# A layer norm between two attention stages, split in two halves and spread over the slots of both

## The diff under test

The norm of batches 0 and 1 moves into the last slots of `cross_attention` (mean in slot COUNT, variance in slot COUNT + 1, the result after the last slot), which now has COUNT + 3 slots instead of COUNT + 7. The last set's normalization, the projection and residual of batch 3, and the norm of batches 2 and 3 move into steps 0 and 1 of `local_layers`. Some buffers and semaphores move to where both stages see them. Cut to its core:

```diff
 (build)
-        layer_norm(nc, g, 1, g["Z"], g["X"])
 (cross_attention)
-    SLOTS = COUNT + 7
+    ln, SLOTS, FIRST = g["ln"], COUNT + 3, slice(0, 2 * T)
 (TensorE, in a slot, ahead of the projections)
+            if n == COUNT:
+                pe.wait_ge(s["mx01"], COUNT)
+                pe.wait_ge(s["res"], 2)
+                nc.tensor.matmul(ps[0][:, :], g["ones"][:, :], Z[:, FIRST], start=True, stop=True).then_inc(ln["mean"], 1)
+            if n == COUNT + 1:
+                pe.wait_ge(ln["squared"], B + 1)
+                nc.tensor.matmul(ps[1][:, :], g["ones"][:, :], q[1][:, :], start=True, stop=True).then_inc(ln["var"], 1)
-        for n in range(SLOTS - 1):
+        for n in range(SLOTS):
 (VectorE)
+            if n == COUNT + 1:
+                dve.wait_ge(ln["mean"], B + 1)
+                nc.vector.tensor_tensor(q[0][:, :], Z[:, FIRST], ps[0][:, :], ALU.subtract).then_inc(ln["centred"], 1)
...
+        dve.wait_ge(ln["rstd"], B + 1)
+        nc.vector.tensor_tensor(X[:, FIRST], q[0][:, :], q[1][:, :], ALU.mult).then_inc(ln["normed"], 1)
 (ScalarE, after the second exponential of the slot)
+            if n == COUNT + 1:
+                act.wait_ge(ln["centred"], B + 1)
+                nc.scalar.activation(q[1][:, :], q[0][:, :], ACT.Square).then_inc(ln["squared"], 1)
+            if n == COUNT + 2:
+                act.wait_ge(ln["var"], B + 1)
+                nc.scalar.activation(q[1][:, :], ps[1][:, :], ACT.Ln, bias=g["eps"][:, 0:1]).then_inc(ln["logvar"], 1)
+                act.wait_ge(ln["logvar"], B + 1)
+                nc.scalar.activation(q[1][:, :], q[1][:, :], ACT.Exp, scale=-0.5).then_inc(ln["rstd"], 1)
 (local_layers; live(0) and not live(PAIRS) is step 0, live(PAIRS) and not live(2 * PAIRS) is step 1)
+    late_rows, SETS = slice(2 * T, 4 * T), B * XH // HG // 2
+    left = [a[:, 1:3, :].rearrange("p n t -> p (n t)") for a in (av, gt)]
 (TensorE)
+            if live(0) and not live(PAIRS) and p == 3:
+                pe.wait_ge(xs_["yn"], SETS)
+                for i in range(2):
+                    o = nc.tensor.matmul(ps[5][:, 0:T], xa["wp"][:, i, :], xa["y"][i][:, :], start=(i == 0), stop=(i == 1))
+                o.then_inc(xs_["wps"], 1)
+            if live(0) and not live(PAIRS) and p == 5:
+                pe.wait_ge(xs_["res"], B)
+                nc.tensor.matmul(ps[6][:, :], g["ones"][:, :], X[:, late_rows], start=True, stop=True).then_inc(ln["mean"], 1)
+            if live(0) and not live(PAIRS) and p == 7:
+                pe.wait_ge(ln["squared"], LNS)
+                nc.tensor.matmul(ps[6][:, :], g["ones"][:, :], left[1], start=True, stop=True).then_inc(ln["var"], 1)
 (VectorE)
-        nc.vector.tensor_copy(X[:, :], X0[:, :]).then_inc(s["x0"], 1)
+        nc.vector.tensor_copy(X[:, early], X0[:, early]).then_inc(s["x0"], 1)
+            if live(0) and not live(PAIRS) and p == 4:
+                dve.wait_ge(xs_["wps"], B)
+                nc.vector.scalar_tensor_tensor(X[:, piece[1]], ps[5][:, 0:T], xa["vec"][:, 4:5], X0[:, piece[1]], ALU.add, ALU.add).then_inc(xs_["res"], 1)
+            if live(0) and not live(PAIRS) and p == 6:
+                dve.wait_ge(ln["mean"], LNS)
+                nc.vector.tensor_tensor(left[0], X[:, late_rows], ps[6][:, :], ALU.subtract).then_inc(ln["centred"], 1)
+            if live(PAIRS) and not live(2 * PAIRS) and p == 1:
+                dve.wait_ge(ln["rstd"], LNS)
+                nc.vector.tensor_tensor(X0[:, late_rows], left[0], left[1], ALU.mult).then_inc(ln["normed"], 1)
+            if live(PAIRS) and not live(2 * PAIRS) and p == 2:
+                dve.wait_ge(ln["normed"], LNS)
+                nc.vector.tensor_copy(X[:, late_rows], X0[:, late_rows]).then_inc(s["x0"], 1)
 (GpSimd)
+                elif live(PAIRS):
+                    pool.wait_ge(s["x0"], 2)
...
+                if p == 1 and not live(PAIRS):
+                    pool.wait_ge(xs_["rc"], SETS)
+                    a7 = xa["Y"][(SETS - 1) % 2]
+                    nc.gpsimd.tensor_tensor(a7[:, :], a7[:, :], xa["sums"][(SETS - 1) % 2][:, :], ALU.mult).then_inc(xs_["ym"], 1)
+                    pool.wait_ge(xs_["ym"], SETS)
+                    nc.gpsimd.tensor_tensor(xa["y"][(SETS - 1) % 2][:, :].rearrange("p (t c) -> p t c", t=TILES), token_order(a7[:, :])[:, 0, ::-1, :],
+                                            token_order(a7[:, :])[:, 1, ::-1, :], ALU.add).then_inc(xs_["yn"], 1)
 (ScalarE)
+            if p == 1 and not live(PAIRS):
+                m = (SETS - 1) % 2
+                act.wait_ge(xs_[f"sums{m}"], 64 * (SETS // 2))
+                nc.scalar.activation(xa["sums"][m][:, :], xa["sums"][m][:, :], ACT.Ln).then_inc(xs_["rln"], 1)
+                act.wait_ge(xs_["rln"], SETS)
+                nc.scalar.activation(xa["sums"][m][:, :], xa["sums"][m][:, :], ACT.Exp, scale=-1.0).then_inc(xs_["rc"], 1)
+            if live(0) and not live(PAIRS) and p == 6:
+                act.wait_ge(ln["centred"], LNS)
+                nc.scalar.activation(left[1], left[0], ACT.Square).then_inc(ln["squared"], 1)
+            if live(PAIRS) and not live(2 * PAIRS) and p == 0:
+                act.wait_ge(ln["var"], LNS)
+                nc.scalar.activation(left[1], ps[6][:, :], ACT.Ln, bias=eps[:, 0:1]).then_inc(ln["logvar"], 1)
+                act.wait_ge(ln["logvar"], LNS)
+                nc.scalar.activation(left[1], left[1], ACT.Exp, scale=-0.5).then_inc(ln["rstd"], 1)
```

More of the change, by code:

```diff
@@ L443, in cross_attention_inputs @@
              (ctxT[:, :], "ctxT"), (hm[:, :], "xa_hm"), (causal[:, :], "xa_causal"))
-    return {"wts": wts, "cw": cw, "vec": vec, "vb": vb, "ctxT": ctxT, "hm": hm, "causal": causal, "loads": loads, "in": g["sem"]("xa_in")}
+    Y, sums = ([sb(f"{n}{i}", [P, 2 * T]) for i in range(2)] for n in ("Y", "sums"))
+    y = [sb(f"y{i}", [P, T]) for i in range(2)]
+    wp = sb("wp", [P, 2, P])
+    s = {n: g["sem"](f"xa_{n}") for n in ("sums0", "sums1", "rln", "rc", "ym", "yn", "wps", "res")}
+    return {"wts": wts, "cw": cw, "vec": vec, "vb": vb, "ctxT": ctxT, "hm": hm, "causal": causal, "loads": loads, "in": g["sem"]("xa_in"),
+            "Y": Y, "sums": sums, "y": y, "wp": wp, "s": s}
 def cross_attention(nc, g, scope):
@@ L482, in cross_attention @@
     Vc = [sb(f"Vc{i}", [P, TILES, XH, XPAD]) for i in range(2)]
-    Y = [sb(f"Y{i}", [P, 2 * T]) for i in range(2)]
-    sums = [sb(f"sums{i}", [P, 2 * T]) for i in range(2)]
-    y = [sb(f"y{i}", [P, T]) for i in range(2)]
+    Y, sums, y, wp = (xa[n] for n in ("Y", "sums", "y", "wp"))
     Wq, Wk, Wcq, Wv = (wts[:, i * P:(i + 1) * P] for i in range(4))
-    wp = sb("wp", [P, 2, P])
     rows_of = sb("rows_of", [P, 3, GROUPS])
@@ L496, in cross_attention @@
     tokens = lambda b, i: slice(b * T + i * P, b * T + (i + 1) * P)
-    names = ["zero", "rows", "kps", "qps", "vps", "s01", "s23", "st01", "st23", "tr", "pv", "wps", "kcev", "kev", "qev", "kz",
-             "ex01", "ex23", "oev", "mx01", "mx23", "qa", "vev", "rln", "rc", "res", "qs", "ym", "yn", "sums0", "sums1"]
-    s = {n: sem(f"xa_{n}") for n in names}
+    names = ["zero", "rows", "kps", "qps", "vps", "s01", "s23", "st01", "st23", "tr", "pv", "kcev", "kev", "qev", "kz",
+             "ex01", "ex23", "oev", "mx01", "mx23", "qa", "vev", "qs"]
+    s = {n: sem(f"xa_{n}") for n in names} | xa["s"]
     block = scope.enter_context(nc.Block())
-    SLOTS = COUNT + 7
+    ln, SLOTS, FIRST = g["ln"], COUNT + 3, slice(0, 2 * T)
     NIN = 16 * len(xa["loads"])
@@ L717, in slot @@
             u, b = n % GROUPS, n // GROUPS
-            if u == 2 and 2 <= b < B + 2:
+            if n == COUNT + 1:
+                dve.wait_ge(ln["mean"], B + 1)
+                nc.vector.tensor_tensor(q[0][:, :], Z[:, FIRST], ps[0][:, :], ALU.subtract).then_inc(ln["centred"], 1)
+            if u == 2 and b >= 2:
                 dve.wait_ge(s["wps"], b - 1)
@@ L961, in local_layers @@
     half = [slice(h * LD, (h + 1) * LD) for h in range(2)]
-    ln, LNS = g["ln"], 2 * B
+    ln, LNS = g["ln"], B + 2
     early, piece = slice(0, 2 * T), [slice(2 * T, 3 * T), slice(3 * T, 4 * T)]
     lane = [slice(0, T), slice(T, 2 * T)]
+    xa, xs_ = g["xa"], g["xa"]["s"]
+    late_rows, SETS = slice(2 * T, 4 * T), B * XH // HG // 2
+    left = [a[:, 1:3, :].rearrange("p n t -> p (n t)") for a in (av, gt)]
+    token_order = lambda a: a.rearrange("p (k t c) -> p k t c", k=2, t=TILES)
     ends = [(t2[0], lane[0], qk[0]), (t2[0], lane[1], qk[0]), (t2[1], lane[0], qk[1])]
@@ L1179, in slot @@
             if not live(0) and p == 5:
-                pe.wait_ge(s["x0"], 2)
+                pe.wait_ge(s["x0"], 3)
                 nc.tensor.matmul(ps[4][:, :], g["ones"][:, :], X[:, early], start=True, stop=True).then_inc(ln["mean"], 1)
```

## The computation

```python
x = _layernorm(x + time_mix(x))
x = _layernorm(x + cross_attention(x, ctx))   # the second layer norm: the one that is split
x = _layernorm(x + local_layers(x))

# cross_attention: 16 heads of 8 channels; causal attention and attention to 64 context rows
att  = where(causal, heads(x @ Wq + bq) @ heads(x @ Wk + bk).T * D ** -0.5, -inf)
y    = softmax(att) @ heads(x @ Wv + bv)
attc = heads(x @ Wcq + bcq) @ heads(ctx @ Wck + bck).T * D ** -0.5
y    = y + softmax(attc) @ heads(ctx @ Wcv + bcv)
out  = y @ Wp + bp

# local_layers: 6 layers, each on all 4 batches
x = local_attention(shift_tokens(x), ...) @ Wo + x    # 16 heads of 64, windows of 32 tokens
x = feed_forward(shift_tokens(x), ...) + x
```

## Where the time went without the edit

| what | value |
|---|---|
| time, median of 3 runs | 1098.97 us (1098.37 to 1102.26) |
| the profiled execution | 1102.83 us, its span 1101.0 us |
| TensorE (PE) busy | 1027.2 us, 93% of the span |
| VectorE (DVE) busy | 861.3 us, 78% |
| ScalarE (ACT) busy | 749.9 us, 68% |
| GpSimd (POOL) busy | 604.8 us, 55% |
| the chain that ended last | 74% of the span on PE, 2% on DVE, 1% on ACT |

### Profiler output for the unedited kernel

The page is one execution under the profiler, slowest core; times in us unless marked ns, Lnnn a source line. Parts: engine busy times, 40 slices in busy tenths (PEclk is TensorE's granted clock), DMA queues, the critical chain, the costliest instruction groups (busy, mean ns, idle before and its releaser), DMA issues.

```text
span 1101.0 us, 46261 instructions
## 1 busy us (share of the span) xinstructions
PE 1027.2 (93%) x18742; PEld 863.3 (78%) x18742; DVE 861.3 (78%) x1973; ACT 749.9 (68%) x1719; POOL 604.8 (55%) x589
## 2 busy tenths in 40 slices
PE   6666999948999999999999999999999999999986
PEld 2554777637888888888888888888888888888873
DVE  5875555427998888888888888888888888888863
ACT  2213365536778777887778877788787887878864
POOL 3213335116666666666666666666666666666630
PEclk9887799978999999999999999999999999999998
DMA  3003000014444443444434444344443444444320
GB/s 107 1 1 107 4 12 12 16 27 122 111 116 122 128 108 104 117 120 124 111 103 115 119 124 114 102 113 119 124 114 105 110 119 124 114 108 107 91 63 20
DMA packets 156485, 101.24 MB, mean 92 GB/s; under 512 B 13904, under 2 KB 154064, under 8 KB 156432
## 3 DMA queue, kind: packets, MB, share of 16 engines
q1 hardware_dynamic: 156432, 100.48, 34.3%
HBM read 70.56 MB, written 25.82 MB: 88 GB/s over the span
## 4 chain that ended last, share of the span: by engine, by line
PE 74%; DVE 2%; ACT 1%; issue 0%; POOL 0%; DVEq 0%; ACTq 0%; POOLq 0%
PE psum L1085 15%; PE psum L1090 8%; PE psum L1142 7%; PE psum L1124 7%; PE psum L1114 7%; PE psum L1133 6%; PE psum L1151 4%; PE psum L1145 4%; PE psum L1134 4%; PE psum L1177 3%; PE psum L1178 3%; PE psum L1165 3%; PE psum L1107 2%; PE psum L1160 1%; PE psum L1157 1%
## 5 line engine op out<-in xcount | busy, mean ns | idle before, releaser
L1358 POOL TENSOR_TENSOR la_qk<-la_qk,la_rn 128x512 f32<-128x512 f32 x192 | 200.2, 1043 | 215.2 <-ACT la_rn L1467 213.4
L1348 POOL TENSOR_TENSOR la_qk<-la_t 128x512 f32<-128x512 f32 x192 | 244.8, 1275 | 44.1 <-DVE la_t L1258 41.1
L1085 PE MATMUL psum<-la_Wqkv,la_xs 128*128 128x256 f32 x768 | 200.3, 384 | 8.7 <-DVE la_xs L1228 4.5
L1257 DVE TENSOR_TENSOR la_t<-psum,la_tab 128x512 f32<-128x512 f32 x192 | 132.7, 691 | 44.0 <-PE psum L1085 38.0
L1085 PEld LDWEIGHTS psum<-la_Wqkv,la_xs 128*128 128x128 f32 x768 | 140.3, 191 | 27.4 <-issue 10.3
L1266 DVE TENSOR_REDUCE la_sf<-la_sq 128x8 f32<-128x512 f32 x192 | 130.4, 679 | 19.7 <-ACT la_sq L1402 17.8
L1402 ACT ACTIVATE la_sq<-psum 128x512 f32<-128x512 f32 x192 | 114.3, 595 | 32.6 <-DVE la_t L1258 26.5
L1380 ACT COPY la_V<-psum 128x256 f32<-128x256 f32 x192 | 71.4, 372 | 91.8 <-PE psum L1090 89.7
L1258 DVE TENSOR_TENSOR la_t<-psum,la_tab 128x512 f32<-128x512 f32 x192 | 130.7, 681 | 0.0
L1090 PEld LDWEIGHTS psum<-la_Wqkv,la_xs 128*128 128x128 f32 x768 | 117.4, 193 | 10.3
L1090 PE MATMUL psum<-la_Wqkv,la_xs 128*128 128x128 f32 x768 | 118.0, 277 | 0.0
(11 more groups left out here) (248 smaller groups left out, 2114.0 us busy)
## 6 DMA issues: line engine op xcount, KB each, us to landing
la_VW<-la_VD SPq DMA_DIRECT2D x384, 128.0 KB, 2.8
la_VD<-la_V SPq DMA_DIRECT2D x96, 256.0 KB, 2.1
la_Wqkv<-in_la_wqkv SPq DMA_DIRECT2D x48, 192.0 KB, 2.8
la_Wo<-in_la_wo SPq DMA_DIRECT2D x48, 64.0 KB, 2.4
la_W<-in_la_w SPq DMA_DIRECT2D x6, 341.0 KB, 3.1
la_xf<-Z SPq DMA_DIRECT2D x23, 64.0 KB, 1.9
la_xf<-Z SPq DMA_DIRECT2D x23, 63.8 KB, 2.0
la_W<-in_la_w SPq DMA_DIRECT2D x6, 192.0 KB, 2.7
```

Of the source, the lines that this page charges most:

```text
L1085: o = nc.tensor.matmul(ps[0][:, i * 2 * P:(i + 1) * 2 * P], xs[:, i * P:(i + 1) * P], Wqkv[:, p, 0:2 * P], start=True, stop=True)
L1257: nc.vector.tensor_tensor(t1[a][:, :], ps[0][:, :], tab[:, bass.ds(j // B * 2 * HALF, HALF)], ALU.mult).then_inc(s["t1"], 1)
L1348: nc.gpsimd.tensor_tensor(swap(qk[p % 4]), swap(t1[a]), swap(t2[a])[:, :, ::-1, :], ALU.add).then_inc(s["rot"], 1)
L1358: nc.gpsimd.tensor_tensor(heads(qk[p % 4][:, :]), heads(qk[p % 4][:, :]), bc(rn[a][:, :], LD), ALU.mult).then_inc(s["qk"], 1)
```

## Timing with the edit

Run time went down by 1.4%.

The kernel with the change took 1085.53 us (median of 4 runs, 1083.75 to 1092.43), beside 1100.62 us for the kernel before (4 runs, 1098.37 to 1103.10). The ratio is 0.9857, 95% interval 0.9816 to 0.9899. The profiled execution after took 1086.27 us, its span 1084.5 us.

The account below looks back on a forecast made before the run. Around the change it took one chain of small operations, with nothing overlapping, to bound the kernel. First local projection 14.4 us earlier, 3 us given back: 1087.5 us, 8 times in 10 between 1083.5 and 1092.

Parts of the forecast that it names:

- The gap: Between last attention product and first local projection: 21.0 us before, some 4.2 us staying after the change.
- each issue: Four transfer issues on SyncE in the gap: about 0.46 us each, as eight took 3.70.
- the end of the block: In the gap before the next stage: about 0.3 us that stays.
- Half of the copy of X: In the gap before the first local projection: about 0.42 us that stays.
- The attention's delay: Attention slots 16 and 17: mean adds about 0.45 us, waiting for a Square and a 512-wide product about 1.8.
- What is given back: Steps 0 and 1 of the local layers: added work costs 3 us, clock left as it was.
- the sum: Whole kernel: first local projection 14.4 us earlier, then 3 us given back.
- The other side: Local layers' loop: rhythm 0.7 us longer in each of 21 steps, about 15 us more, 1102 us; slower: chance 0.03.

Follow-up runs that it names:

- the early half: Against the kernel before, only batches 0 and 1 are normed in the last attention slots; the rest stays serial between the stages: 1097.70 us, ratio 0.9988.

## Afterwards

### Why the prediction was right

The prediction was 1087.5 us, faster, and 1085.53 was measured.

**The main cause.** Cross-attention ended in a serial chain in which TensorE waited: from the last attention product to the first local projection it was 21.03 us, with four transfers, two activations, two GpSimd operations, a projection, a residual and a whole norm one after another. The change leaves 5.36 us. Between two VectorE operations that enclose the change, the profiled executions took 87.96 us before and 74.68 after, 13.28 less. With the last projection put back behind the last attention slot and the norm still split, the gap was 12.45 us and the stretch 83.51 us; so 4.45 us come with the norm and 8.83 with the projection's chain, of which 7.09 are the gap and 1.74 a lower clock in the first step of the local layers. Timed as a whole, that kernel is faster than before by 2 to 10 us (1097.47 us beside 1099.99, ratio 0.9944, 0.9910 to 0.9978), which holds the 4.45.

**The gap.** The prediction let 4.2 us remain; 5.36 did. The transfers were mis-sized: it took 0.46 us for each issue from weight loads on the same queue, but the four that turn the sums took 2.40 us, 0.60 each:

```profile
223.52 2.40 SPq L527 DMA_DIRECT2D xa_sums<-xa_Y  x4
226.57 3.70 SPq L1053 DMA_DIRECT2D la_Wo<-in_la_wo  x8
```

The next stage began 0.65 us behind the last issue, where the prediction had 0.3 for the end of the block. From the end of the Y copy (223.49) to the first instruction of the next stage (226.57) it is 3.08 us, not 2.1. Half of the copy of X costs 0.57 us, where the prediction had 0.42, half of the 0.84 of the whole.

**The attention's delay.** The attention now ends later, by 2.25 us as predicted and 2.35 as measured, and by the way that was named: TensorE waits for a Square behind an exponential and then does a 512-wide product ahead of the projection. For that reason the early half by itself gained nothing: with it alone the kernel took 1097.70 us beside 1099.99, ratio 0.9988 (0.9956 to 1.0020).

**What is given back.** Here the estimate failed in size and in one of its parts. It counted 3 us for the work in steps 0 and 1 and left the clock as it was. With that work left out, step 0, the first batch of the first local layer, took 27.83 us, with it 29.24: it costs 1.4 us. Most of that lies in the two slots with the norm's products, which took 3.95 and 4.71 us in place of 3.21 and 4.14. The rest fits beside other work: the late projection, 1.03 us of TensorE, made its slot 0.13 us longer, and ScalarE's logarithm and exponential for the last set, 1.24 us, one slot 0.24. The clock gave about as much in return. Before, the first three slots of step 0 had TensorE at the low level in whole or in part (1.48, 2.05 and 2.05 us for a slot's first four products); after, only the first had (2.05, then 1.10). With TensorE kept busy through the gap of the old kernel, the same step took 27.83 us in place of 29.15. So 1.4 us paid and 1.3 returned leave 55.82 us before and 55.86 after from the first local projection to the second of the enclosing operations, and the net gain is 13.3 us, not the 11.4 of the sum.

**The clock as a cause.** The mean granted clock rose from 0.968 to 0.976, 8.7 us if a full clock's time were counted for it, and it is not the main reason. Ten products whose results nobody reads, added to the old kernel, took the low clock out of the chain and of all but the first slot of step 0. That gave 4.07 us between the enclosing operations and nothing that the times show (ratio 0.9990, 0.9956 to 1.0024). Part of that is inside the change's 13.28: its norm and its last projection no longer run at the low clock between the stages. Against the old kernel with TensorE kept busy, the change still shortens the stretch by 9.21 us (83.89 to 74.68). The Trainium skill, "TensorE: Matmul & The Clock Gate", section "HAM oscillation — how this bites in real kernels", says that a TensorE that waits long falls back and starts its next work cold, at the low clock. The trace after agrees (a slot's first four products 2.05 us after 5.36 us of idleness, 1.10 four microseconds later). The trace before agrees only in part: after 4.53 us of idleness the first four took 1.48 us, and those of the next two slots 2.05.

**The other side.** The prediction feared a loop that settles in a rhythm 0.7 us longer. In all six kernels the steps of the loop follow each other at 34.33 us within 0.2, whatever happened before them. The local layers take over the head start whole: 775.96 and 775.93 us for the same 23 steps.

**What was luck.** The measured median fell by 15.1 us, more than the 13.3 of the touched stretch. The profiles differ by 2.91 us ahead of the change, 2.04 of it because the first norm's products ran at another clock (3.75 and 1.97 us for the same eight); that the medians differ for the same reason is not shown. The interval of the ratio, 11 to 20 us, holds both. The sum also came near because its errors partly cancelled: it had the first local projection 14.4 us earlier, which was 13.3 in the touched stretch, and then gave back 3 us, which was nothing net.

### What to carry to other kernels

Where a stage drains through a chain of small operations, put that chain into the next stage's first steps and start the next stage with whatever part of the data is ready; here batches 0 and 1 were ready and the others not needed for two steps. Here, moving only the half that was not last in the chain gained nothing (ratio 0.9988); what ends last decides. The Trainium skill, "DMA: Bandwidth & Descriptors", section "Rules for kernel authors", says to issue a transfer early, compute, and wait late: the trace agrees, since the 3.8 us that ScalarE had waited for the last sums have no row of their own any more (its logarithm at 233.61 us follows other work).

When single runs spread by more than the effect, fence the changed stretch with two instructions that every variant has, and compare those.

### What the runs showed of the hardware that was not expected

The stretch ahead of the change, the same instructions in all six kernels up to the last addition into `qa`, ended between 209.38 and 214.85 us in their profiles: 5.5 us of spread in a fifth of the run, while the steps of the loop behind it repeat within 0.2 us. Where the clock falls in the early stages differs from profile to profile: the eight products of the first norm's means, each time after the same 1.03 us of idleness, took 1.96 or 1.97 us in two of the six and 3.75 us in four. That is not all of the spread, since this norm already began between 89.57 and 93.02 us. The Trainium skill, "TensorE: Matmul & The Clock Gate", section "What's actually happening", calls the number of cold products variable from run to run; the first norm's products in these profiles agree.

A block of the program did not wait for its transfers to land, but it did wait for their issue: four small ones on SyncE held the next stage for 2.40 us while every other engine was done. The last of them was issued from 225.3 to 225.92 us, and such a transfer lands 1.9 us after its issue (median), so at 227.2 us or later by estimate; the next stage began at 226.57.
